# Two passes of expert scatters, with a bound on the row index

### What is the reference?

```
x = x + cross_attention(layernorm(x), context)
t = layernorm(x)                                   # 16384 tokens x 256
w2, i2 = top_k(softmax(t @ gate_w.T), 2)
y = relu(einsum('nh,edh->ned', t, expert_w) + expert_b)
x = x + sum over k in (0, 1) of y[n, i2[n, k]] * w2[n, k]
```

### Which lines change?

Both scatters of the expert passes get a bound: the highest index that is written is `DUMP - 1` in pass 0 and `TOK - 1` in pass 1. A row with an index above it is not written anywhere, and that is no error. The scatters are issued as before, 143 in each pass, and each still counts 16 on its semaphore.

```diff
                         pool.indirect_dma_start(
                             out=bins[1] if k == 0 else out, in_=row_in[:, t, :] if k == 0 else y[:, t, :],
                             out_offset=bass.IndirectOffsetOnAxis(ap=put_at[:, t:t + 1], axis=0),
-                            in_offset=None).then_inc(s_put[j], 16)
+                            in_offset=None, bounds_check=DUMP - 1 if k == 0 else TOK - 1, oob_is_err=False
+                        ).then_inc(s_put[j], 16)
```

### What did one profiled run look like?

How to read it: one execution, slowest core, us unless ns; L and a number is a source line. 1 busy time by engine, 2 the same in 40 slices (tenths; PEclk the granted TensorE clock), 3 DMA queues, 4 the chain that set the end, 5 groups by cost and what they waited for, 6 DMA issues and landing times.

```text
span 1068.8 us, 23261 instructions
## 1 busy us (share of the span) xinstructions
PE 864.6 (81%) x5549; PEld 736.6 (69%) x5550; DVE 696.1 (65%) x2867; ACT 607.0 (57%) x1722; POOL 586.0 (55%) x704
## 2 busy tenths in 40 slices
PE   5999898999989989999858777776778777777773
PEld 4777676777777777777727677766675667777763
DVE  5888998898888898889935555554453434444432
ACT  4777887887878788788713333333332434434332
POOL 3367655555555555555525555555553565565555
PEclk9999999999999999999968887788878988888876
DMA  6426456555556556455156767667766877776761
GB/s 193 134 75 191 146 171 209 174 176 183 187 167 209 171 178 204 164 189 193 42 158 207 250 221 223 223 230 230 238 219 202 282 253 238 238 261 207 245 220 64
DMA packets 138513, 207.50 MB, mean 194 GB/s; under 512 B 39718, under 2 KB 75049, under 8 KB 138185
## 3 DMA queue, kind: packets, MB, share of 16 engines
q1 hardware_dynamic: 113740, 131.56, 39.9%
q0 software_dynamic: 24448, 74.14, 18.5%
q10 hardware_dynamic: 256, 1.08, 0.3%
HBM read 89.91 MB, written 118.97 MB: 195 GB/s over the span
## 4 chain that ended last, share of the span: by engine, by line
PE 53%; issue 14%; another core or an unknown queue 12%; DVE 7%; ACT 6%; DMA 3%; SPq 2%; POOL 1%; ACTq 0%; DVEq 0%; POOLq 0%
PE ps_mg L697 7%; PE ps_q L709 6%; PE ps_mg L731 5%; PE ps_att L675 5%; PE ps_h2t L719 3%; PE ps_kv L663 2%; PE ps_kv L664 2%; PE ps_kv L665 2%; PE ps_ht L689 2%; PE ps_q L830 2%; DVE kvm L1123 2%; ACT row_head L983 2%; PE ps_q L832 2%; PE ps_q L831 2%
## 5 line engine op out<-in xcount | busy, mean ns | idle before, releaser
L638 POOL DMA_INDIRECT bins<-row_in,put_at x143 | 141.7, 991 | 123.1 <-DVE row_in L1328 85.7
L638 POOL DMA_INDIRECT out_rows<-xh,put_at x143 | 143.1, 1001 | 106.7 <-DVE xh L1333 67.6
L623 POOL DMA_INDIRECT bins<-rows x128 | 132.0, 1031 | 75.9 <-POOL rows L616 50.3
L709 PE MATMUL ps_q<-h_t,wq 128*128 128x256 f32 x512 | 134.3, 385 | 8.3 <-ACT h_t L935 6.6
L581 POOL TENSOR_TENSOR c_rest<-c_sb,c_head 128x240 fp32r<-128x240 f32 x64 | 44.1, 690 | 163.1 <-ACT c_head L867 90.4
L1328 DVE SCALAR_TENSOR_TENSOR row_in<-row_in 128x256 f32<-128x256 f32 x144 | 63.1, 480 | 106.9 <-ACT row_in L995 106.9
L830 PE MATMUL ps_q<-we_head,row_head 128*128 x288 | 98.0, 340 | 26.1 <-issue 17.0
L709 PEld LDWEIGHTS ps_q<-h_t,wq 128*128 128x128 f32 x512 | 92.8, 193 | 26.4 <-issue 10.9
L832 PE MATMUL ps_q<-we,row_head 128*128 x288 | 92.1, 320 | 13.9 <-issue 13.8
L731 PEld LDWEIGHTS ps_mg<-wg_centred,h_t 128*128 128x128 f32 x512 | 64.8, 196 | 54.5 <-issue 48.5
L831 PE MATMUL ps_q<-we_head,row_rest 128*128 x288 | 90.6, 315 | 12.0 <-issue 11.9
(11 more groups left out here) (180 smaller groups left out, 2669.4 us busy)
## 6 DMA issues: line engine op xcount, KB each, us to landing
bins<-zeros SPq DMA_DIRECT2D x48, 768.0 KB, 4.5
row_in<-bins SPq DMA_DIRECT2D x128, 260.0 KB
row_in<-bins SPq DMA_DIRECT2D x160, 132.0 KB
xh<-in_x SPq DMA_DIRECT2D x64, 256.0 KB
c_sb<-in_ctx_t SPq DMA_DIRECT2D x64, 120.0 KB
we<-in_we_t SPq DMA_DIRECT2D x8, 512.0 KB, 6.8
bins<-row_in,put_at POOLq DMA_INDIRECT x143
out_rows<-xh,put_at POOLq DMA_INDIRECT x143
```

Source lines behind the costliest of these rows:

```text
L623: pool.indirect_dma_start(out=bins[0], in_=r[:, t, :], out_offset=bass.IndirectOffsetOnAxis(ap=r[:, t, POS_COL:POS_COL + 1].bitcast(I32), ...
L638: pool.indirect_dma_start(out=bins[1] if k == 0 else out, in_=row_in[:, t, :] if k == 0 else y[:, t, :], out_offset=bass.IndirectOffsetOnA ...
L709: mm = pe.matmul(ps_q[dc][:, 0:S], wq[:, c, dc * P:(dc + 1) * P], h_t[:, c, :, :], start=(c == 0), stop=(c == KC - 1))
```

### How fast was the old version?

| | before |
|---|---|
| time, median of 3 runs | 1075.84 us |
| the profiled execution: time / span | 1070.55 / 1068.8 us |
| TensorE busy, share of the span | 81% |
| VectorE, ScalarE, GpSimd busy | 65%, 57%, 55% |
| software DMA queue (the scatters) | 74.14 MB, 18.5% of 16 engines' span |
| hardware DMA queue | 131.56 MB, 39.9% |

### Faster or slower?

The edit hardly moved the run time (+0.3%).

| | before | after |
|---|---|---|
| time, median of 42 runs each | 1074.07 us (1065.6 to 1078.98) | 1077.09 us (1071.86 to 1081.99) |
| ratio, 95% interval | | 1.003 (1.0018 to 1.0041) |
| the profiled execution: time / span | 1070.55 / 1068.8 us | 1077.3 / 1075.5 us |
| software DMA queue | 74.14 MB, 18.5% | 68.20 MB, 17.2% |

The kernel became slower by 0.3%, 3 us, where 5 us less were forecast. The writes did go: 1920 rows x (2080 + 1024) bytes are 5.96 MB, and the queue moved 5.94 MB less. Single executions of either kernel spread over some 10 us, so the 6.7 us between the two profiled spans are not the effect; what can be read from these two traces are durations and the paths of single events.

What follows compares the result with a forecast made beforehand. No engine was taken to fill a pass; the loop of load, multiply, sum, scatter and reload set the order. Savings of 2 us (reloads), 1 us (boundary) and 2 us (end) made 5 us less: 1071 us, range 1060 to 1084.

Steps and rivals of the forecast that it cites:

- GpSimd's waits would hide some 0.2 us for each scatter: At GpSimd's scatters: its waits for VectorE, 65.9 and 67.6 us, would hide some 0.2 us per scatter, less in bursts.
- 2 us from the reloads of slots in pass 0: Pass 0's loading queue waits 20.2 us in all for scatters before reloading slots; dropping writes was estimated to save 2 us.
- The boundary, 1 us: Between the passes, where the queue waits 4.1 us and the last tiles are mostly pads: 1 us saved.
- The end, 2 us: After the last scatter, issued 7.4 us before the span's end: with tiles of pads little is left to land, 2 us saved.
- the comparison of every index: Work the bound adds to each scatter; the prediction said no row prices it and gave it no term in the sum.
- Its own way to the other side: Bounded scatter takes 0.5 us more of GpSimd, 72 us a pass, using up idle time: about 1088 us; slower had chance 0.25.

### Why was the prediction wrong?

**Main cause.** The kernel takes 0.3% longer because the bounded form of the scatter costs time, and nearly all of the rows that it drops were off the path. With a bound that drops nothing the kernel is slower by 0.37% (0.21 to 0.52%), 4.0 us, as much as with the change itself (0.30%, 0.18 to 0.41%). Two things of the form are longer. The instruction takes 985 ns in place of 960, and with the register move ahead of it the first scatter of a burst starts 0.88 us after VectorE's sum in place of 0.82. Which of the two costs is not shown by a run of its own: the run that was to have the move alone did not execute it. The traces of pass 0 speak for the move. Without it, at 987 ns a scatter and with all rows of the pass dropped, 16 scatters and their loads (a trip) took 28.45 us against 28.39 without a bound; with it and all rows kept they took 28.61. The same numbers would come out if the dropped rows gave back what the longer instruction costs.

**The step that failed first: that GpSimd's waits would hide some 0.2 us for each scatter,** so that the sum had the price of the bound at zero. A bound that drops nothing adds 25 ns to a scatter and 0.06 us to the start of a burst, a fraction of that, and it cost 4.0 us. GpSimd was waiting for VectorE for 133 us in the two passes, and the prediction took that for slack. It is not: with a small memset ahead of each scatter a burst of eight started 0.20 us later and was no longer than before, and yet the trip of two bursts grew by 0.43 us; the wait ahead of the burst did not take the delay up. The scatters are one link of a closed loop: load, transpose, multiply, weigh, sum, scatter, and the slot is loaded again once its scatter has landed. In the kernel before, the queue waited 17 times for such a landing in the 18 half trips of pass 0. If GpSimd idles ahead of a burst because the rest of the loop is then at work, what delays the burst delays the loop. That reading fits these numbers; no run opens the loop to prove it.

**The step that failed next: 2 us from the reloads of slots in pass 0.** It took a share of the 20.2 us that the loading queue waited for scatters. With all rows of pass 0 dropped, 38 MB less written and the DMA share of that stage down from 0.68 to 0.31, a trip was shorter by at most 0.16 us, 1.4 us over nine trips, and part of that may be the missing move. The change drops a tenth of those rows.

**The boundary, 1 us, was right for the landing.** The last scatter of pass 0 landed 2.08 us after its start in place of 3.18. That the kernel ended sooner for it is not shown. The Trainium skill, in "DMA: Bandwidth & Descriptors", section "Anatomy of one DMA — SWDGE (gpsimd) path", gives a fixed cost of about 2.0 us to such a DMA whatever its size; the 2.08 us of a scatter of few rows or none agree with that, and an estimate by that figure leaves 1.2 us of the 3.18 to be gained.

**The end, 2 us, was mis-sized: it gave 0.** The prediction took 2 us of the 7.4 us behind GpSimd's last scatter for landing that would go. The DMA engines were idle for the last 5.8 us of them, and with next to nothing left to write the span still ended 8.4 us after the start of the last scatter, as before.

**What no row priced.** The prediction said that the comparison of every index had no price in the rows, and then carried it in the sum as zero. Its own way to the other side (0.5 us more for each scatter, 1088 us) had the right direction, with a price twenty times the 25 ns. With 0.64 us more for each the kernel took 65 us more, since GpSimd then needs 30.4 us for sixteen scatters and bounds the trip. The measured 1077.09 us lie inside the stated range of 1060 to 1084, but only because that range was wide enough for both signs.

**What stays open.** Whether the 25 ns, the register move or the longer program costs the 4.0 us; a bound of another value than 0 with all rows dropped would separate the move from the rows. How GpSimd's time reaches the end is not one rate either. Over all 286 scatters the bound that drops nothing added 5.8 us of busy time (291.6 us against 285.8 without a bound) and 2.1 us of later starts, for 4.0 us of the kernel's time; the small memset lost 17.9 us for 7.6 us of later starts. Most of the memset's loss fell into pass 1 (253.7 us from its first to its last scatter in place of 239.3 us without additions), where trips without additions already vary between 25.1 and 29.1 us; why they do was not tried. ScalarE's stall of about 7 us in each half trip, the longest wait of pass 0, has a releaser that the profile does not name. It was there at any number of written bytes: 101.3 us in all between 600 and 800 us with every row written, 96.8 us with none.

### What carries over to other kernels?

Idle time of an engine inside a closed loop is not slack by itself: look at whether its waits recur once in each turn of the loop with the same length, and then charge a delay of its first instruction in a turn to the loop's period, at first in full. Before bytes are saved, ask which wait a landing ends last; a DMA share of 0.68 says nothing of that, and here 38 MB less moved the pace by half a per cent at most. A term without a price in the rows goes into the range with both signs, not into the sum as zero. And before the time of a run is read as the price of an added instruction, look for that instruction in its trace: a register move that nothing reads was not there, and the ratio of 1.0001 was the kernel before once more.

### What did the runs show of the hardware?

A row that the bound drops moves no bytes, but the number of packets stays: the scatters' queue shows 24448 packets with every row written, with a tenth of the rows dropped and with all rows of a pass dropped, while its bytes fall from 74.14 to 68.20 and 36.15 MB. Small packets became more: the whole execution has 39718 packets under 512 B with all rows kept, 41148 with the change and 48869 with all rows of pass 0 dropped. Nor does GpSimd get done sooner with dropped rows: 985 ns for a bounded scatter that keeps all rows, 985 to 987 ns for one that drops all, 960 to 963 ns without a bound, for rows of 2080 bytes and of 1024 alike. A bound other than 0 came with a register move of 29 ns ahead of each scatter (286 in the trace), a bound of 0 with none.

The Trainium skill, in "DMA: Bandwidth & Descriptors", section "Anatomy of one DMA — SWDGE (gpsimd) path", calls the making of descriptors small, with many of them before its cost shows. No run here separates it from the rest of the instruction, but a scatter of 128 rows holds GpSimd for 0.96 us, and 286 of them for some 285 us.
